# A graph attention and expert kernel: the weighing wait of each quad of gathers is split in two

## The edit

The first two gathers of quad g wait until lanes 0 and 1 of quad g - 15 are weighed, the third until all four lanes are. Before, the first gather waited for all four. No other line changes.

```diff
             def gather(g):
                 a_red.wait(pool, g - DEPTH)
-                b_wv.wait(pool, 2 * (g + DEPTH - PLACES) + 1)
+                b_wv.wait(pool, 2 * (g + DEPTH - PLACES))
                 for u in range(4):
+                    if u == 2:
+                        b_wv.wait(pool, 2 * (g + DEPTH - PLACES) + 1)
                     if u in (1, 2):
                         a_prod.wait(pool, 2 * (g - DEPTH) + 1 + u if g >= DEPTH else -1)
                     pool.indirect_dma_start(ring[:, u, place(g) * D:(place(g) + 2) * D], None, kv_table,
```

## The computation

```python
K = (enh @ Wk + bk).reshape(N, H, D)
V = (enh @ Wv + bv).reshape(N, H, D)
...
mod_k = K[src] + 0.2 * rel[:, None, :]
scores = jnp.einsum('ehd,ehd->eh', Q[dst], mod_k) / D ** 0.5
seg_max = jax.ops.segment_max(scores, dst, num_segments=N)
ex = jnp.exp(scores - seg_max[dst])
denom = jax.ops.segment_sum(ex, dst, num_segments=N)
w = ex / denom[dst]
agg = jax.ops.segment_sum(w[:, :, None] * V[src], dst, num_segments=N)
```

## Baseline

| | |
|---|---|
| time, median of 3 runs | 1163.87 us |
| profiled execution: time, span | 1163.53 us, 1161.5 us |
| edge phase's gathers (line 633) | 440, from 81.7 to 650.2 us of the span |
| GpSimd on line 633 | 419.9 us busy, 954 ns each; 155.9 us idle just before them |
| VectorE busy, 280 to 380 us | 97.16 of 100 us |
| ScalarE busy, 280 to 380 us | 89.88 of 100 us |
| GpSimd busy, 280 to 380 us | 73.88 of 100 us, 78 gathers |

### One profiled run, no edit

One profiled execution on the slowest core, in us unless ns is written; L12 is line 12 of the kernel. 1 busy time (PEld: TensorE's weight loads), 2 busy tenths in 40 slices (PEclk: granted clock), 3 DMA queues, 4 the chain that ended last, 5 costly groups with the idle time before them and its releaser, 6 DMA issues.

```text
span 1161.5 us, 23319 instructions
## 1 busy us (share of the span) xinstructions
PE 1000.8 (86%) x6812; PEld 809.9 (70%) x6813; DVE 883.8 (76%) x1856; ACT 660.2 (57%) x2365; POOL 714.8 (62%) x717
## 2 busy tenths in 40 slices
PE   8988777787788788778878789868999999999997
PEld 3445555676566566556656576746999999999996
DVE  5667999999999999999999988995444444344442
ACT  5552478898898889889889755753111111111111
POOL 5557777777777777777777385613555555445653
PEclk9998989999999999999999989868999999999999
DMA  7247877888887888788877730275534446554332
GB/s 235 100 153 221 241 245 234 256 244 240 249 246 239 243 252 247 239 246 260 243 247 236 232 118 10 87 249 151 141 72 109 120 82 190 123 144 110 48 50 27
DMA packets 113870, 208.51 MB, mean 180 GB/s; under 512 B 20283, under 2 KB 65131, under 8 KB 113771
## 3 DMA queue, kind: packets, MB, share of 16 engines
q0 software_dynamic: 47488, 132.68, 41.6%
q1 hardware_dynamic: 60853, 72.95, 19.3%
q10 hardware_dynamic: 5430, 1.73, 0.7%
HBM read 184.75 MB, written 22.54 MB: 178 GB/s over the span
## 4 chain that ended last, share of the span: by engine, by line
PE 40%; DVE 25%; issue 15%; POOL 8%; DMA 7%; ACT 2%; DVEq 2%; SPq 0%; POOLq 0%; ACTq 0%; PEldq 0%
PE qe_ps L1926 15%; PE bank L1935 9%; POOL ring L633 8%; DVE ring L882 6%; DMA ring<-kv_table,src_idx 5%; PE bank L1926 5%; DVE ring L876 3%; DVE score L888 3%; DVE acc L894 3%; PE qe_ps L1654 2%; PE qe_ps L1843 1%; PE bank L1654 1%; PE qe_ps L1915 1%; PE bank L1778 1%; DVE smax L916 1%
## 5 line engine op out<-in xcount | busy, mean ns | idle before, releaser
L633 POOL DMA_INDIRECT ring<-kv_table,src_idx x440 | 419.9, 954 | 155.9 <-issue 106.9
L1506 ACT ACTIVATE wv<-ring,wgt 128x64 f32<-128x64 f32 x1628 | 406.1, 340 | 0.5
L1737 PE MATMUL qe_ps<-q,hot_t 128*128 x1320 | 195.1, 285 | 97.6 <-DVE ring L882 95.6
L1737 PEld LDWEIGHTS qe_ps<-q,hot_t 128*128 128x128 bf16 x1320 | 119.2, 100 | 148.5 <-issue 128.9
L698 POOL DMA_INDIRECT out<-room,slot_i x64 | 116.2, 1815 | 156.5 <-DMA out<-room,slot_i 82.8
L1625 ACT ACTIVATE act<-qe_ps 128x512 f32<-128x512 f32 x64 | 38.2, 597 | 295.4 <-PE bank L1926 150.3
L1926 PEld LDWEIGHTS qe_ps<-xg_t,ring 128*128 128x128 f32 x1536 | 181.4, 192 | 5.6 <-issue 1.5
L1926 PE MATMUL qe_ps<-xg_t,ring 128*128 128x128 f32 x1536 | 182.0, 275 | 2.0 <-DVE ring L1235 1.3
L1778 PE MATMUL bank<-wv,hotf 128*128 128x260 f32 x588 | 162.1, 404 | 7.2 <-DVE acc L894 7.2
L882 DVE TENSOR_TENSOR ring<-ring,qe_ps 128x512 f32<-128x512 f32 x220 | 148.6, 676 | 0.4 <-issue 0.2
L876 DVE TENSOR_TENSOR ring<-ring,bank 128x1024 f32<-128x1024 f32 x110 | 133.2, 1211 | 20.2 <-DMA ring<-kv_table,src_idx 20.1
(11 more groups left out here) (337 smaller groups left out, 1402.0 us busy)
## 6 DMA issues: line engine op xcount, KB each, us to landing
ring<-in_w SPq DMA_DIRECT2D x48, 512.0 KB, 5.3
d_row<-d_rows SPq DMA_DIRECT2D x55, 256.0 KB
t_row<-t_rows SPq DMA_DIRECT2D x110, 64.0 KB
ring<-kv_table,src_idx POOLq DMA_INDIRECT x440
kv_table<-ring SPq DMA_DIRECT2D x25, 256.0 KB, 2.0
out<-acc SPq DMA_DIRECT2D x26, 128.0 KB, 1.7
x_table<-ring SPq DMA_DIRECT2D x26, 128.0 KB, 1.9
ring<-in_x SPq DMA_DIRECT2D x12, 256.0 KB, 8.5
```

The lines of the kernel that those rows point to most:

```text
L633: pool.indirect_dma_start(ring[:, u, place(g) * D:(place(g) + 2) * D], None, kv_table, bass.IndirectOffsetOnAxis(ap=src_idx[:, 4 * g + u:4 ...
L1506: ins = act.activation(wv[:, g % WV_N, u, h, 0:HD], v_rows(g)[:, u, h * HD:(h + 1) * HD], ACT.Copy, scale=w[:, col:col + 1])
L1737: ins = pe.matmul(q_ps[p % AHEAD][:, u * D:(u + 1) * D], hot_t[:, p // 4 % HB_N, hot_cols(p, u)], tile_of(q3, q_tiles[p % 4])[:, k * D:(k ...
```

## Expected

The prediction took VectorE to set the pace in the edge phase, with GpSimd's gathers mattering only where VectorE runs out of rows. Its sum was 1163.9 + 0 - 0 = 1163.9 us, 8 times in 10 between 1162.6 and 1165.4.

## Timing with the edit

The kernel now needs 0.86% more time.

The changed kernel takes 1174.58 us (median of 4 runs, 1174.19 to 1175.56) against 1164.62 us for the kernel before; the ratio is 1.0086, 95% interval 1.0072 to 1.01. The profiled execution took 1175.56 us.

A forecast was written before the change was run, and what follows sets the result against it.

The forecast's parts named there:

- the old weighing wait never ended last: Ahead of a quad's first gather: the weighing wait was met 6.2 us earlier, so asking for less removes 0 us.
- the long gap that the view of waits puts on ScalarE's line 1516: 1.12 us gap at 403.76: a third gather waiting for VectorE's second product; line 1516's end there is a coincidence.
- the added wait, being met, hides in the 0.30 us gap and costs 0 us: Ahead of the third gather in 95 quads: one met wait more, hidden in the fixed 0.30 us gap, 0 us.
- The rival: Extra wait not hidden: 0.05 us in each of 95 quads, 4.7 us of GpSimd, half passed on, 1166.3 us; slower: 0.06.

## Afterwards

### Why the prediction was wrong

**Right: the old weighing wait never ended last.** The prediction gave 0 us for what the change removes, as the wait ahead of the first gather had been met 6.2 us before it was needed, and the long gap that the view of waits puts on ScalarE's line 1516 belongs to a third gather, which waits for VectorE's product. It judged this from one gather; the whole trace bears it out. Of the 10.6 us in 18 gaps, 7.2 us are in 7 long gaps, all of third gathers, and 11 are bare gaps of 0.30 us. No first gather of the 95 quads with the weighing wait has a gap over 0.33 us. The runs agree: the change with its two waits ahead of the third gather in the other order takes 1166.1 us against 1165.95 us for the kernel before (ratio 0.9999, interval 0.9986 to 1.0013), though it releases the first two gathers just as early.

**Wrong: that the added wait, being met, hides in the 0.30 us gap and costs 0 us.** This is the step that failed. The argument was that gathers with two waits and with none show the same 0.30 us gap. That holds where all waits are met in time, and the 95 added instructions cost nothing in themselves: with the two waits swapped they are all there and the time is that of the kernel before. What the argument left out is which of two waits the gather carries and which stands alone. Written as weighing wait, then product wait, the gather carries the first, and the product wait, which is the one that ends late, becomes an instruction of its own ahead of the gather. The gather then starts 0.75 us after the product's end in place of 0.27 us, in 20 of the 22 third gathers that are late (whose gap is more than 0.33 us). Each such gap loses up to 0.48 us. Gathers that used to find their product just in time are late too, so the late ones went from 13 to 22.

**The main cause of the measured 0.9%: this later start of the third gather after VectorE's product.** The full weighing wait kept ahead of the first gather, with only the always met wait added ahead of the product wait of the third, reproduces it: 1174.15 us, ratio 1.0077, beside 1174.58 us and 1.0086 for the change. The same met wait ahead of the second gather's product wait moves the 0.75 us to the second gathers and gives the third ones their 0.27 us back; this kernel takes 1170.38 us. There the 0.48 us delays are made up by shorter waits of the third gathers, and the 3.3 us that the gathers take longer are as much as three second gathers lose, which start 3.28 us after their product. They too have the wait instruction for the product ahead of them; why the step behind it is longer there stays open.

**The sum as it should have been.** Third gathers' gaps beyond 0.30 us: 9.6 us before, 15.8 us after, so 6.2 us more; the second gathers' 0.4 us more, the first's 0.2 us less; the gathers' busy time 0.6 us more; together 7.0 us, as from first to last gather 575.4 us pass in place of 568.4. The path is short of slack there: VectorE waits 25.7 us for gathered rows, before 20.1 us. The difference of the medians is 10.0 us; against the later and larger set of runs of the kernel before (1165.95 us) it is 8.6 us. What lies between 7.0 us and these isn't traced to a wait. Part of it is most likely scatter in the start of the kernel: its first gather is at 81.7 us in the profile of the kernel before and between 84.8 and 85.7 us in the four others, among them the one whose median time equals that of the kernel before.

**The rival was named, with the wrong mechanism and size.** The slower way that was held likely at 6% had each of 95 extra waits cost 0.05 us, 2.4 us in all after halving. In truth the 75 whose product had ended in time cost nothing, and the 20 whose product ends late cost up to 0.48 us each. The range ended at 1165.4 us, and the measured time is 9 us above it. A sign of the cost was in the trace before: 29 long gaps of the gathers (more than 0.33 us; 16 on second and 13 on third gathers) already hung on a product, 0.27 us behind its end, so whatever lengthens the way from product to gather shows there.

### What to carry to other kernels

Here a gather carried one of the waits written ahead of it, in all five traces the first written, and a second one became an instruction of its own. Write first the wait that ends last, and those that are met long before behind it: the same two waits cost 0.0% in one order and 0.9% in the other. Before loosening a wait, ask not only whether it ends last but whether the new wait takes another one's place, and count the gaps in which that other one does end last.

### What the runs showed of the hardware

On GpSimd, from the end of a VectorE product to the start of an indirect DMA that waits for it, 0.27 us pass if the DMA instruction carries the wait, and 0.75 us if a wait instruction ahead of it does; the DMA follows the wait instruction by 0.715 us, and at three gathers, in quads 28, 54 and 80, by 3.25 us (with the added wait ahead of the second gather; in the kernel before, two of these three go out with the bare 0.30 us). A reading of this, which no run takes apart: an instruction whose wait it carries itself is already in the engine's queue when the semaphore arrives, while behind a wait instruction it is still to be fetched and pushed. The Trainium skill, "Advanced Engine Details and Errata", section "Sequencer Loop", describes the first half: engine instructions are pushed into a queue and wait there for their semaphores. The 0.27 us agree with that. The second half is argued from the 0.715 and 3.25 us alone: the same section says that other engine instructions can be read and queued while a control instruction is executed, which these two numbers don't show for a wait instruction.

The gap between two gathers with no late wait is 0.30 us whether zero, one or two waits stand between them: a met wait instruction (0.017 us in the records) is hidden wholly, by the 946 ns of the gather ahead of it.

And the releaser that a view of waits names is inferred, and can be a coincidence. ScalarE's line 1516 was named for a 1.12 us gap at 403.76 us of the kernel before, though that gather waits for nothing of ScalarE: the wait instruction recorded just ahead of it, at 403.535, is that of the next quad's first gather. And in the changed kernel "issue" was named for the 0.53 us gap at 404.13, which is a wait for VectorE's product.
